# Decoder block on Trainium2: the quantised feed-forward layer in three regions instead of eight

## Chip, cores and metric

The kernel runs on one core of one Trainium2 chip. The metric is the device time of one execution in microseconds.

## The reference, cut to what matters

The program is a decoder of twelve sub-layers, each followed by x = layernorm(x + f(x)), on x of 8 samples x 256 tokens x 256 features. The change lies in one of them, the sixth (L1_ffn), and nowhere else:

```python
def _L1_ffn_ref(x, w_gate, w_up, w_down):          # w_gate, w_up: 768 x 256; w_down: 256 x 768
    x = act_qdq(x)                                  # 16 bits, one scale for the whole tensor
    up = act_qdq(x @ lpbq_dequant(w_up).T)          # weights: 4 bits, one scale per 32 values
    gate = act_qdq(x @ lpbq_dequant(w_gate).T)
    sig = fixed_qdq_u16(jax.nn.sigmoid(gate))
    gate = act_qdq(gate * sig)
    o = act_qdq(gate * up)
    return o @ lpbq_dequant(w_down).T
```

act_qdq divides by a scale (largest absolute value of the whole tensor / 32767), rounds and multiplies again. So each act_qdq needs the whole of its input before it can begin. All arithmetic is float32.

## The kernel before

The stages of the decoder are built by phase functions; phase_quantised is this layer. Everything stays in SBUF: x_all (all tokens), ug = up and gate (each 128 partitions x 6 chunks x 2048 tokens), the transposed weights wug (w_up, w_gate) and wd (w_down).

A *region* is a block of programs, one per engine, that wait on each other by semaphores only; region() ends with a barrier of all engines and clears the semaphores. A Fori loop repeats the same region. link (Chain) makes the next DVE instruction wait for the one in front.

1. quantise_weights (one region): the three weights are loaded; DVE takes the maximum of x (L2007) for the scale sx, and then quantises each weight in six operations (L2014 to L2019); PE transposes it in 12 pieces (L2032), ScalarE copies the pieces out of PSUM.
2. up_and_gate (Fori, four passes of 512 tokens, a region each): DVE quantises the tokens (L1818, L1820), PE transposes them (L1832), ScalarE copies them (L1846), and then PE makes 12 *units*, one per chunk of 128 features of up and of gate: two matmuls of 128x512 per unit (L1839) into a ring of four banks of PSUM. ScalarE copies a unit out (L1849), and DVE takes its largest absolute value (L1824).
3. gate_products (one region). A Scale makes one scale out of the maxima: PE transposes a column (L1795), DVE reduces it (L1804), PE broadcasts it (L1797), DVE makes scale and inverse (L1806, L1807). Four follow one another: su and sg (up, gate), s2, so. Rounding is done by *raising*: multiply by the inverse and add ROUND = 1.5 * 2^23 (ScalarE, L1916), then subtract ROUND and multiply by the scale (DVE L1885, L1897; for up POOL, L1940). First loop, for each of six chunks of gate: raise, lower, tanh (L1928), raise its sigmoid (L1930), lower it (L1861), product (L1862), maximum (L1864); up is raised beside it. Second loop, again by chunk: raise and lower gate (L1897), product with up (odd chunks DVE L1902, even ones POOL L1945), maximum (L1893).
4. down (Fori, two passes of four samples, a region each): DVE copies x of the samples to x[s] (L1958), quantises the products (L1962, L1964), PE multiplies with w_down (L1981, 12 matmuls per sample), DVE adds x and normalises (norm_dve: L234 to L241, with POOL's power of -1/2, L249), and copies the result back to x_all (L1972).

in_order runs generators by the places that they yield and so fixes each engine's instruction order; straight runs one generator from end to end.

## Time and profile before

| | |
|---|---|
| Time, median of 3 runs | 2431.7 us (2427.06 to 2431.85) |
| Profiled execution: time / span | 2429.67 us / 2427.9 us |
| Busy share of the span | PE 79%, DVE 55%, ACT 39%, POOL 17% |
| Layer: first stage with up and gate | 152.1 us |
| Layer: gate_products | 101.3 us |
| Layer: down, both passes | 66.7 us |

Busy time is not time on the path: with barriers between regions, a stretch is as long as its longest chain. The granted clock is TensorE's, as a share of 2.4 GHz; 0.50 is its low level, 1.2 GHz. "idle before <- X" in a row says how long the engine was idle and whose work ended that.

### The profile page before, as it was taken

To read this page: it belongs to the slowest core of one execution; us is meant where nothing else is said; L and a number is where in the kernel's file an instruction comes from. 1 tells how busy PE (TensorE), PEld (TensorE's weight loads), DVE (VectorE), ACT (ScalarE), POOL (GpSimd) and SP (SyncE) were. 2 spreads that over 40 slices of the span, in tenths; PEclk is the share of its full clock that TensorE was granted. 3 is DMA by queue.
4 is the path that set the end of the run, shared out by engine and by line. 5 is a ranking of instruction groups with operands and counts; after the bars stand their busy time and mean duration, and the time that the engine had idled before them with its cause. 6 is when DMAs were issued, how large, how long until landed. Compare 5 with 4: busy or idle time off the path is not lost. (4 is left out here: it accounts for less than half of the span.)

```text
span 2427.9 us, 34921 instructions
## 1 busy us (share of the span) xinstructions
PE 1907.2 (79%) x13155; PEld 1390.7 (57%) x13155; DVE 1343.5 (55%) x2867; ACT 940.4 (39%) x2583; POOL 407.5 (17%) x390
## 2 busy tenths in 40 slices
PE   7788787878887585045999899999998788886891
PEld 3555576767666332034567786568775666665560
DVE  6788744444354534873474542664626479457445
ACT  2122242423342124600372831564624852862232
POOL 0344410000000000413352000340001002003005
PEclk9999989998999687567999999899999899899895
DMA  5000055050500100003000000000002201001334
GB/s 177 1 0 1 1 205 206 1 206 1 206 1 1 39 0 0 0 1 115 1 2 10 9 1 1 1 1 1 1 2 60 71 17 36 1 1 35 121 107 117
DMA packets 66714, 106.73 MB, mean 44 GB/s; under 512 B 13792, under 2 KB 48823, under 8 KB 66551
## 3 DMA queue, kind: packets, MB, share of 16 engines
q1 hardware_dynamic: 63194, 96.04, 11.8%
q0 software_dynamic: 3072, 8.39, 1.1%
q8 instruction: 104, 1.70, 0.3%
q14 instruction: 56, 0.46, 0.1%
q10 hardware_dynamic: 288, 0.13, 0.0%
HBM read 52.20 MB, written 52.35 MB: 43 GB/s over the span
## 5 line engine op out<-in xcount | busy, mean ns | idle before, releaser
L587 ACT ACTIVATE second_P<-banks,second_most 128x120 f32<-128x120 f32 (+2 forms) x512 | 193.3, 418 | 34.7 <-DVE second_most L625 29.8
L609 POOL TENSOR_TENSOR second_P<-second_P,second_ri 128x256 f32<-128x256 f32 (+1 forms) x128 | 102.7, 828 | 184.9 <-DVE second_ri L630 184.7
L625 DVE TENSOR_REDUCE second_most<-banks 128x2 f32<-128x256 f32 (+1 forms) x192 | 104.1, 584 | 52.6 <-PE banks L513 52.5
L625 DVE TENSOR_REDUCE third_most<-banks 128x2 f32<-128x512 f32 x128 | 81.1, 684 | 90.6 <-PE banks L501 90.4
L587 ACT ACTIVATE third_P<-banks,third_most 128x256 f32<-128x256 f32 x256 | 118.4, 492 | 15.3 <-DVE third_most L625 15.3
L1774 POOL TENSOR_TENSOR sq_out<-S,q 128x512 f32<-128x512 f32 x64 | 90.5, 1421 | 182.3 <-ACT S L1756 182.3
L587 ACT ACTIVATION_READ_ACCUMULATOR second_P<-banks,second_most 128x1 f32 x512 | 118.4, 233 | 0.0
L501 PE MATMUL banks<-second_kT,second_qT 16*128 16x120 f32 (+2 forms) x1024 | 99.6, 323 | 1.3 <-issue 1.1
L208 ACT ACTIVATE second_P<-banks 128x512 f32<-128x512 f32 x24 | 14.5, 603 | 220.8 <-PE banks L199 154.5
L249 POOL TENSOR_TENSOR first_rstd<-first_mv,minus_half 128x2 f32<-128x2 f32 x32 | 22.5, 702 | 460.5 <-DVE first_mv L237 460.5
L527 PE MATMUL banks<-ident,second_P 128*128 128x128 f32 (+1 forms) x640 | 97.2, 298 | 0.0
L1706 PE MATMUL banks<-work,minus_same_block 128*128 128x512 f32 x128 | 71.9, 645 | 32.2 <-DVE work L1663 32.2
L1756 ACT ACTIVATE S<-work 128x512 f32<-128x512 f32 x64 | 40.4, 631 | 145.3 <-DVE work L1671 145.3
L1795 PE MATMUL banks<-ident,gmax 128*1 128x128 f32 x5 | 1.7, 331 | 108.2 <-DVE gmax L1890 51.7
L527 PEld LDWEIGHTS banks<-ident,second_P 128*128 128x128 f32 (+1 forms) x640 | 77.1, 151 | 11.6 <-issue 11.4
L593 ACT ACTIVATE second_PT<-banks 128x512 f32<-128x512 f32 (+1 forms) x96 | 59.4, 625 | 62.2 <-PE banks L527 62.2
L527 PE MATMUL banks<-ident,third_P 128*128 128x128 f32 x512 | 81.0, 317 | 0.0
L635 DVE COPY second_PT<-banks 128x512 f32<-128x512 f32 (+1 forms) x96 | 66.1, 688 | 25.0 <-PE banks L527 23.9
L501 PEld LDWEIGHTS banks<-second_kT,second_qT 16*128 16x128 f32 x1024 | 66.8, 191 | 22.3 <-issue 17.4
L527 PEld LDWEIGHTS banks<-ident,third_P 128*128 128x128 f32 x512 | 69.8, 166 | 11.1 <-issue 11.1
L249 POOL TENSOR_TENSOR second_rstd<-second_mv,minus_half 128x2 f32<-128x2 f32 x24 | 16.6, 692 | 344.4 <-DVE second_mv L237 344.4
L1709 PEld LDWEIGHTS banks<-v,spread 128*128 128x128 f32 x256 | 52.0, 203 | 37.7 <-issue 33.7
(464 smaller groups left out, 4787.0 us busy)
## 6 DMA issues: line engine op xcount, KB each, us to landing
rows<-zero_rows SPq DMA_DIRECT2D x4, 9728.0 KB, 30.6
xr<-rows SPq DMA_DIRECT2D x47, 128.0 KB, 2.0
rows<-yr SPq DMA_DIRECT2D x47, 128.0 KB, 1.7
first_mask_u<-in_mask SPq DMA_DIRECT2D x16, 240.0 KB, 2.9
first_maskT_u<-in_maskT SPq DMA_DIRECT2D x8, 480.0 KB, 6.1
xT_all<-in_xT SPq DMA_DIRECT2D x4, 512.0 KB, 6.3
x_all<-in_x SPq DMA_DIRECT2D x1, 2048.0 KB, 14.1
f<-in_w2f SPq DMA_DIRECT2D x2, 1024.0 KB, 9.3
```

Source lines behind the costliest of these rows:

```text
L249: pool.tensor_tensor(b.rstd[s][:, :], b.mv[s][:, :, 1], b.minus_half[:, :], ALU.pow)\
L501: last = pe.matmul(ps[:, bank, cols], lhsT=qT[row(j, DH), c, t * P:(t + 1) * P], rhs=kT[row(j, DH), c, 0:cols.stop - cols.start], start=(n ...
L527: last = pe.transpose(ps[0:ks, bank, to:to + P], b.P[s][:, bank, lo:lo + ks], b.ident[:, :])
L587: act.activation(b.P[s][:, at_j, cols], ps[:, at_j, cols], ACT.Exp, bias=b.most[s][:, at_j, n * TILES + t:n * TILES + t + 1], accum_out=b. ...
L593: act.activation(b.PT[s][0:ks, 0:banks, :], ps[0:ks, 0:banks, :], ACT.Copy).then_inc(g(L + "_pT", s), 1)
L609: pool.tensor_tensor(exps, exps, b.ri[s][:, t, head:head + 2].unsqueeze(2) .to_broadcast([P, 2, cols.stop - cols.start]), ALU.mult).then_i ...
L625: dve.tensor_reduce(dst, src, X, ALU.max, negate=True).then_inc(g(L + "_mx", s), 1)
L635: dve.tensor_copy(b.PT[s][0:ks, 1, :], ps[0:ks, 1, :]).then_inc(g(L + "_pT2", s), 1)
L1706: pe.matmul(b.pst[:, bank, :], lhsT=b.minus_same_block[:, :], rhs=b.work[:, c, :], start=True, stop=False, skip_group_check=True)
L1709: last = pe.matmul(b.pst[:, bank, m * SEQ:(m + 1) * SEQ], lhsT=b.spread[:, 2 * i + m, :], rhs=at(b.v0, h, n), start=False, stop=True, skip ...
L1756: act.activation(b.S[:, h, 2 * i:2 * i + 2, :], two(b.work[:, c, :]), ACT.Tanh)\
L1774: pool.tensor_tensor(two(b.sq_out[:, c, :]), b.S[:, h, 2 * i:2 * i + 2, :], wide(at(b.q0, h, n)), ALU.mult).then_inc(g("s_q", n), 1)
```

## The change

- quantise_weights is gone as a function; its work stands in up_and_gate, which is now one region over all 2048 tokens. The units run over all of up (24, by tokens and chunk) and then all of gate. The instruction order of each engine is written out: tokens(i) is the quantisation and transposition of 512 tokens, weights(n) that of w_up, w_gate, w_down. The ring of units has three banks, as two banks serve tokens and three the weights.
- The scale su is made in that region, after the first six units of gate. ScalarE raises up between copies of gate's units, in pairs; POOL lowers it there.
- gate_products no longer holds su or up's quantisation. In the second loop DVE subtracts ROUND and multiplies with up in one operation; s2's scale is left out of the products and put into the scale and inverse of so (two further DVE operations on one column). POOL has no work there.
- down is one region over eight samples with four sets of buffers. It reads and writes x_all in place, without copies; ScalarE raises, DVE lowers. The order on DVE is given by in_order: quantisation of sample n at place 6n, its normalisation at 6n + 9.

```diff
-POOL_PRODUCTS, DVE_PRODUCTS = (0, 2, 4), (1, 3, 5)
+XT = 4
+X_BANKS, WEIGHT_BANK, UNIT_BANKS = 2, 2, 3
...
+    def dve(self, dve, link, unit=None):
 
         g, b, n, c = self.g, self.b, self.name, self.col
         dve.wait_ge(g(n + "_row"), 1)
-        dve.tensor_reduce(b.gone[0:1, c:c + 1], b.pst[0:1, self.col, 0:P], X, ALU.max).then_inc(g(n + "_one"), 1)
+        dve.tensor_reduce(b.gone[0:1, c:c + 1], b.pst[0:1, self.bank, 0:P], X, ALU.max).then_inc(g(n + "_one"), 1)
         dve.wait_ge(g(n + "_all"), 1)
-        link(dve.tensor_scalar(b.scale[:, c:c + 1], b.pst[:, self.col, P:P + 1], 1.0 / QMAX, 1e-12, ALU.mult, ALU.max))
+        largest = b.pst[:, self.bank, P:P + 1]
+        if unit is not None:
+            link(dve.tensor_scalar(b.scale[:, c:c + 1], largest, unit, None, ALU.mult))
+            largest = b.scale[:, c:c + 1]
...
+            link(dve.tensor_scalar(b.inv[:, c:c + 1], b.inv[:, c:c + 1], unit, None, ALU.mult))
+
+
+def up_and_gate(nc, g, b, block):
+
+    sx, su = Scale(g, b, "sx", 6, 0), Scale(g, b, "su", 1, 0)
+    units = [(w, i, m) for w in range(2) for i in range(XT) for m in range(FC)]
+    half = len(units) // 2
...
+        def tokens(i):
+            q = b.xq[:, i * XT:(i + 1) * XT, :]
+            link(dve.tensor_scalar(q, b.x_all[:, i * XT:(i + 1) * XT, :], b.inv[:, 6:7], ROUND, ALU.mult, ALU.add))
+            dve.tensor_scalar(q, q, -ROUND, b.scale[:, 6:7], ALU.add, ALU.mult).then_inc(g("xq"), 1)
...
+        def largest(n):
+            w, i, m = units[n]
             dve.wait_ge(g("ug_copy"), n + 1)
-            dve.tensor_reduce(b.umax[:, w, m, bass.ds(i, 1)], b.ug[w][:, m, bass.ds(i * 512, 512)], X, ALU.max,
+            dve.tensor_reduce(b.umax[:, w, m, i:i + 1], b.ug[w][:, m, i * 512:(i + 1) * 512], X, ALU.max,
                               apply_absolute_value=True).then_inc(g("ug_max"), 1)
+
+        dve.memset(b.raise_round[:, 0:1], ROUND).then_inc(g("rounds"), 1)
+        dve.memset(b.raise_round[:, 1:2], ROUND + 32768.0).then_inc(g("rounds"), 1)
+        dve.tensor_reduce(b.gmax[:, 6:7], b.x_all[:, :, :], XY, ALU.max, apply_absolute_value=True)\
+           .then_inc(g("sx_max"), 1)
+        sx.dve(dve, link)
+        tokens(0)
+        weights(0)
+        tokens(1)
+        weights(1)
+        tokens(2)
+        tokens(3)
+        for n in range(half):
+            largest(n)
+        dve.wait_ge(g("ug_max"), half)
+        dve.tensor_reduce(b.gmax[:, 1:2], b.umax[:, 0, :, :], XY, ALU.max).then_inc(g("su_max"), 1)
+        su.dve(dve, link)
+        dve.nop().then_inc(g("scales"), 1)
+        weights(2)
+        for n in range(half, len(units)):
+            largest(n)
...
+        def products(first):
+            for n in range(first, first + FC):
...
+                if n >= UNIT_BANKS:
+                    pe.wait_ge(g("ug_copy"), n - UNIT_BANKS + 1)
...
+        sx.pe(pe)
+        tokens(0)
+        weights(0)
+        tokens(1)
+        pe.wait_ge(g("wqT"), 3)
+        products(0)
+        tokens(2)
+        products(FC)
+        weights(1)
+        tokens(3)
+        products(2 * FC)
+        pe.wait_ge(g("xqT"), XT)
+        products(3 * FC)
+        pe.wait_ge(g("wqT"), 6)
+        products(half)
+        su.pe(pe)
+        products(half + FC)
+        weights(2)
+        products(half + 2 * FC)
+        products(half + 3 * FC)
...
+        def copies(first, raised=()):
+            for n in range(first, first + FC):
+                w, i, m = units[n]
+                act.wait_ge(g("ug"), n + 1)
+                act.activation(b.ug[w][:, m, i * 512:(i + 1) * 512], b.pst[:, 5 + n % UNIT_BANKS, :], ACT.Copy)\
+                   .then_inc(g("ug_copy"), 1)
+                if n - first < len(raised):
+                    if n == first:
+                        act.wait_ge(g("scales"), 1)
+                        act.wait_ge(g("rounds"), 2)
+                    m = raised[n - first]
+                    act.activation(b.ug[0][:, m, :], b.ug[0][:, m, :], ACT.Identity, scale=b.inv[:, 1:2],
+                                   bias=b.raise_round[:, 0:1]).then_inc(g("up_up"), 1)
+        tokens(0)
+        weights(0)
+        tokens(1)
+        copies(0)
+        tokens(2)
+        copies(FC)
+        weights(1)
+        tokens(3)
+        copies(2 * FC)
+        copies(3 * FC)
+        copies(half)
+        copies(half + FC, (0, 1))
+        weights(2)
+        copies(half + 2 * FC, (2, 3))
+        copies(half + 3 * FC, (4, 5))
+    @block.gpsimd
+    def _(pool):
+        for m in range(FC):
+            pool.wait_ge(g("up_up"), m + 1)
+            pool.tensor_scalar(b.ug[0][:, m, :], b.ug[0][:, m, :], -ROUND, b.scale[:, 1:2], ALU.add, ALU.mult)\
+                .then_inc(g("uq"), 1)
...
-        su.dve(dve, link)
...
-        largest = lambda m: link(dve.tensor_reduce(b.fmax[:, 1, m:m + 1], gate[:, m, :], X, ALU.max,
-                                                   apply_absolute_value=True))
         for m in range(FC):
             dve.wait_ge(g("gate_up"), FC + m + 1)
-            dve.tensor_scalar(gate[:, m, :], gate[:, m, :], -ROUND, b.scale[:, 3:4], ALU.add, ALU.mult)\
-               .then_inc(g("g3"), 1)
-            if m in DVE_PRODUCTS:
-                dve.wait_ge(g("g3"), m + 1)
-                dve.wait_ge(g("uq"), m + 1)
-                link(dve.tensor_tensor(gate[:, m, :], gate[:, m, :], up[:, m, :], ALU.mult))
-                largest(m)
-        for n, m in enumerate(POOL_PRODUCTS):
-            dve.wait_ge(g("product"), n + 1)
-            largest(m)
+            link(dve.scalar_tensor_tensor(gate[:, m, :], gate[:, m, :], -ROUND, up[:, m, :], ALU.add, ALU.mult))
+            link(dve.tensor_reduce(b.fmax[:, 1, m:m + 1], gate[:, m, :], X, ALU.max, apply_absolute_value=True))
         dve.tensor_reduce(b.gmax[:, 4:5], b.fmax[:, 1, :], X, ALU.max).then_inc(g("so_max"), 1)
-        so.dve(dve, link)
+        so.dve(dve, link, b.scale[:, 3:4])
...
-            raised(up, m, 1, "up_up")
...
-        for m in POOL_PRODUCTS:
-            pool.wait_ge(g("g3"), m + 1)
-            pool.wait_ge(g("uq"), m + 1)
-            pool.tensor_tensor(gate[:, m, :], gate[:, m, :], up[:, m, :], ALU.mult).then_inc(g("product"), 1)
...
+    @block.scalar
+    def _(act):
+        for n in range(NB):
+            s, gn = sample(n)
+            if gn.turn:
+                act.wait_ge(g("L1f_out", s), gn.at("L1f_out", 0))
+            act.activation(b.oq[s][:, :, :], b.ug[1][:, :, n * SEQ:(n + 1) * SEQ], ACT.Identity, scale=b.inv[:, 4:5],
+                           bias=b.raise_round[:, 0:1]).then_inc(g("raised", s), 1)
     @block.vector
     def _(dve):
         link = Chain(dve, g("dve_chain"))
-        for s in range(DOWN):
-            for t in range(TILES):
-                dve.tensor_copy(b.x[s][:, t, :], b.x_all[:, bass.ds((i * DOWN + s) * TILES + t, 1), :]
-                                .rearrange("p a n -> p (a n)")).then_inc(g("x_in", s), 1)
-        for s in range(DOWN):
-            o = b.oq[s]
-            link(dve.tensor_scalar(o[:, :, :], b.ug[1][:, :, bass.ds((i * DOWN + s) * SEQ, SEQ)], b.inv[:, 4:5],
-                                   ROUND, ALU.mult, ALU.add))
-            dve.tensor_scalar(o[:, :, :], o[:, :, :], -ROUND, b.scale[:, 4:5], ALU.add, ALU.mult)\
+        def whole(n):
+            s, gn = sample(n)
+            yield 6 * n
+            dve.wait_ge(g("raised", s), gn.at("raised", 1))
+            dve.tensor_scalar(b.oq[s][:, :, :], b.oq[s][:, :, :], -ROUND, b.scale[:, 4:5], ALU.add, ALU.mult)\
                .then_inc(g("oq", s), 1)
-        for s in range(DOWN):
-            dve.wait_ge(g("x_in", s), TILES)
-            straight(norm_dve(dve, link, Sample(g, s, 0), b, s, "L1f", 0, 0))
-        for s in range(DOWN):
-            dve.wait_ge(g("L1f_x", s), TILES)
-            for t in range(TILES):
-                dve.tensor_copy(b.x_all[:, bass.ds((i * DOWN + s) * TILES + t, 1), :].rearrange("p a n -> p (a n)"),
-                                b.x[s][:, t, :]).then_inc(g("x_out", s), 1)
+        in_order([whole(n) for n in range(NB)] +
+                 [norm_dve(dve, link, sample(n)[1], b, n % DOWN, "L1f", 0, 6 * n + 9) for n in range(NB)])
...
-
-            region(nc, lambda g, block: quantise_weights(nc, g, b, block))
-            with nc.Fori(0, 4) as i:
-                region(nc, lambda g, block: up_and_gate(nc, g, b, block, i))
+            b.xq, b.xqT = sbi("xq", [P, NB * TILES, D]), sbi("xqT", [P, DC, TOKENS])
+
+            region(nc, lambda g, block: up_and_gate(nc, g, b, block))
...
-        with nc.Fori(0, NB // DOWN) as i:
-            region(nc, lambda g, block: down(nc, g, b, block, i))
+        region(nc, lambda g, block: down(nc, g, b, block))
```

## Rows read from the trace of the kernel before

**Rows 1.** The page of the profile, its head.
```profile
span 2427.9 us, 34921 instructions
```

**Rows 2.** Windows view: stretch, its length, busy us of PE, PEld, DVE, ACT, POOL, granted clock, DMA.
```profile
796.70:948.81 152.11, 107.55 (x263) 52.80 (x263) 64.39 (x78) 38.70 (x70) 0.00 (x0) 0.80 0.05 16
...
949.83:1051.09 101.26, 3.13 (x12) 1.89 (x12) 85.74 (x57) 58.76 (x30) 35.59 (x9) 0.51 0.00 0
...
1052.48:1119.20 66.72, 47.21 (x192) 39.97 (x192) 43.00 (x112) 0.00 (x0) 5.53 (x8) 0.81 0.00 0
```

**Rows 3.** Timeline, first stage and first pass: start us, us, engine, line, operation, idle before.
```profile
802.96 1.75 DVE L2014 TENSOR_REDUCE wsc<-wnat 128x48 f32<-128x1536 f32 x1
...
810.06 2.82 PE L2032 MATMUL banks<-ident,wnat 128*128 128x128 f32 x12 [7.53 <-DVE wnat L2019]
...
828.70 0.75 DVE L1818 TENSOR_SCALAR xq<-x_all,inv 128x1024 f32 x1 [4.79 <-PEq L2069]
...
830.29 1.97 PE L1832 MATMUL banks<-ident,xq 128*128 128x128 f32 x8 [3.51 <-DVE xq L1820]
...
859.01 0.76 DVE L1818 TENSOR_SCALAR xq<-x_all,inv 128x1024 f32 x1 [1.44 <-PEq L2069]
```

**Rows 4.** Timeline of ScalarE and DVE, first and last pass.
```profile
836.92 0.60 ACT L1849 ACTIVATE up<-banks 128x512 f32 x1 [3.60 <-PE banks L1839]
...
855.78 0.60 ACT L1849 ACTIVATE gate<-banks 128x512 f32 x1 [1.12 <-PE banks L1839]
...
947.27 0.60 ACT L1849 ACTIVATE gate<-banks 128x512 f32 x1 [1.12 <-PE banks L1839]
...
948.12 0.69 DVE L1824 TENSOR_REDUCE umax<-gate  x1 [1.14 <-ACT gate L1849]
```

**Rows 5.** Timeline of gate_products.
```profile
952.74 4.08 ACT L1916 ACTIVATE gate<-gate,raise_round,inv 128x2048 f32<-128x2048 f32 x2 [4.87 <-DVEq L1882]
...
968.49 1.23 DVE L1861 TENSOR_SCALAR sig<-sig 128x2048 f32<-128x2048 f32 x1 [0.61 <-ACT sig L1930]
...
1003.72 0.16 DVE L1890 TENSOR_REDUCE gmax<-fmax 128x1 f32<-128x6 f32 x1
...
1007.87 1.29 DVE L1897 TENSOR_SCALAR gate<-gate,scale 128x2048 f32<-128x2048 f32 x1 [2.22 <-ACT gate L1916]
...
1032.23 5.47 POOL L1945 TENSOR_TENSOR gate<-gate,up 128x2048 f32<-128x2048 f32 x1 [5.87 <-DVE gate L1897]
...
1033.38 6.46 DVE L1902 TENSOR_TENSOR gate<-gate,up 128x2048 f32<-128x2048 f32 x1
...
1049.16 0.16 DVE L1907 TENSOR_REDUCE gmax<-fmax 128x1 f32<-128x6 f32 x1
```

**Rows 6.** Timeline of w_down, first region.
```profile
1056.22 23.61 PE L1981 MATMUL banks<-wd,quantised_oq 128*128 128x256 f32 x96 [5.52 <-DVE quantised_oq L1964]
...
1064.40 0.69 DVE L234 TENSOR_TENSOR quantised_r<-banks,quantised_x 128x512 f32<-128x512 f32 x1 [2.29 <-PE banks L1981]
...
1079.94 0.69 DVE L234 TENSOR_TENSOR quantised_r<-banks,quantised_x 128x512 f32<-128x512 f32 x1 [1.68 <-PE banks L1981]
...
1083.36 1.70 DVE L1972 COPY x_all<-quantised_x 128x256 f32 x8
```

**Rows 7.** Groups by line, the layer: busy us, mean ns, idle before.
```profile
L1916 ACT ACTIVATE up<-up,raise_round,inv 128x2048 f32<-128x2048 f32 x6 | 12.5, 2079 | 0.0
...
L1862 DVE SCALAR_TENSOR_TENSOR gate<-sig,gate 128x2048 f32<-128x2048 f32 x6 | 13.8, 2293 | 0.2
...
L1940 POOL TENSOR_SCALAR up<-up,scale 128x2048 f32<-128x2048 f32 x6 | 20.1, 3357 | 188.5 <-ACT up L1916 188.5
...
L1964 DVE TENSOR_SCALAR quantised_oq<-quantised_oq,scale 128x1536 f32<-128x1536 f32 x8 | 8.2, 1019 | 0.3
```

**Rows 8.** Windows view: inside one pass, and a busy stretch of the next stage.
```profile
837.00:857.60 20.60, 18.67 (x44) 7.98 (x42) 8.23 (x12) 7.08 (x12) 0.00 (x0) 1.00 0.00 0
...
1212.00:1273.00 61.00, 56.39 (x700) 37.59 (x702) 43.87 (x104) 46.69 (x185) 33.29 (x42) 1.00 0.01 2
```

More of the change, by code:

```diff
@@ L1827, in _, with tokens @@
+        dve.nop().then_inc(g("scales"), 1)
+        weights(2)
+        for n in range(half, len(units)):
+            largest(n)
     @block.tensor
     def _(pe):
-        pe.wait_ge(g("xq"), 1)
-        for c in range(DC):
-            for t in range(T4):
-                last = pe.transpose(b.pst[:, c, t * P:(t + 1) * P], b.xq[:, t, c * P:(c + 1) * P], b.ident[:, :])
-        last.then_inc(g("xqt"), 1)
-        pe.wait_ge(g("xqT"), 1)
-        for n, (w, m) in enumerate(units):
-            if n >= 4:
-                pe.wait_ge(g("ug_copy"), n - 3)
-            for c in range(DC):
-                last = pe.matmul(b.pst[:, 2 + n % 4, :], lhsT=b.wug[w][:, c, m * P:(m + 1) * P],
-                                 rhs=b.xqT[:, c, :], start=(c == 0), stop=(c == DC - 1), skip_group_check=True)
-            last.then_inc(g("ug"), 1)
+        def tokens(i):
+            pe.wait_ge(g("xq"), i + 1)
+            if i >= 1:
+                pe.wait_ge(g("xqT"), i)
+            for c in range(DC):
+                for t in range(XT):
+                    last = pe.transpose(b.pst[:, c, t * P:(t + 1) * P], b.xq[:, i * XT + t, c * P:(c + 1) * P],
+                                        b.ident[:, :])
+            last.then_inc(g("xqt"), 1)
@@ new lines, in weights @@
+        def weights(n):
+            pe.wait_ge(g("wq"), n + 1)
+            if n >= 1:
+                pe.wait_ge(g("wqT"), 3 * n)
+            for k in range(12):
+                a, c = (k // 2, k % 2) if n < 2 else (k // 6, k % 6)
+                last = pe.transpose(b.pst[:, WEIGHT_BANK + k // 4, (k % 4) * P:(k % 4 + 1) * P],
+                                    b.wnat[n][:, a, c * P:(c + 1) * P], b.ident[:, :])
+                if k % 4 == 3:
+                    last.then_inc(g("wqt"), 1)
@@ new lines, in products @@
+        def products(first):
[3 more added lines that the diff above has]
+                    pe.wait_ge(g("ug_copy"), n - UNIT_BANKS + 1)
+                for c in range(DC):
+                    last = pe.matmul(b.pst[:, 5 + n % UNIT_BANKS, :], lhsT=b.wug[w][:, c, m * P:(m + 1) * P],
+                                     rhs=b.xqT[:, c, i * 512:(i + 1) * 512], start=(c == 0), stop=(c == DC - 1),
+                                     skip_group_check=True)
+                last.then_inc(g("ug"), 1)
@@ L1844, in _, with tokens @@
     def _(act):
[L1845 to L1850 removed]
+        def tokens(i):
+            act.wait_ge(g("xqt"), i + 1)
+            act.activation(b.xqT[:, :, i * 512:(i + 1) * 512], b.pst[:, 0:X_BANKS, :], ACT.Copy).then_inc(g("xqT"), 1)
@@ new lines, in weights @@
+        def weights(n):
+            for q in range(3):
+                act.wait_ge(g("wqt"), 3 * n + q + 1)
+                bank = b.pst[:, WEIGHT_BANK + q, :]
+                if n < 2:
+                    dst = b.wug[n][:, :, q * 2 * P:(q + 1) * 2 * P].rearrange("p c (a o) -> p a c o", a=2)
+                    ins = act.activation(dst, bank.rearrange("p (a c o) -> p a c o", a=2, c=2), ACT.Copy)
+                else:
+                    for j in range(4):
+                        k = 4 * q + j
+                        ins = act.activation(b.wd[:, k % 6, (k // 6) * P:(k // 6 + 1) * P],
+                                             bank[:, j * P:(j + 1) * P], ACT.Copy)
+                ins.then_inc(g("wqT"), 1)
@@ L1869, in _ @@
     def _(pe):
-        for sc in (su, sg, s2, so):
+        for sc in (sg, s2, so):
             sc.pe(pe)
@@ L1930, in _, with down @@
             act.activation(s, s, ACT.Identity, scale=32768.0, bias=up_by(1)).then_inc(g("sig_up"), 1)
[L1931 removed]
         act.wait_ge(g("scales"), 2)
         for m in range(FC):
[L1934 to L1951 removed]
+            raised(m, 3)
+DOWN = 4
+def down(nc, g, b, block):
+    sample = lambda n: (n % DOWN, Sample(g, n, n // DOWN))
+    @block.scalar
[6 more added lines that the diff above has]
+                           bias=b.raise_round[:, 0:1]).then_inc(g("raised", s), 1)
     @block.vector
@@ L2056 @@
+        for n in range(NB):
+            s, gn = sample(n)
+            straight(norm_pool(pool, gn, b, s, "L1f", 0))
 class Buffers:
```

131 lines of the change are left out of this document (33 added, 98 removed).

## The prediction, made before the change ran

> **What bounds the kernel now.** The page gives the span, 2427.9 us [rows 1]. Its chain of work that ended last lies in the last stage, so it can't price a change in the middle; the quantised layer has to be read by itself. I cut it with the windows view at its region borders [rows 2]: 152.1 us from the weights' quantisation to the last product of up and gate, 101.3 us of gate_products, 66.7 us of w_down; with the borders some 323 us, 13% of the span. The reader should see that no engine fills any of the three: PE 107.6 of 152.1 us, DVE 85.7 of 101.3, PE 47.2 of 66.7. Regions follow one another through barriers, so every microsecond of a region's longest chain is a microsecond of the kernel. The timeline then gives each chain [rows 3 to 6].
>
> In the first stage PE waits for DVE: one weight takes 7.1 us on DVE (802.96 to 810.06) before PE gets 12 transposes [rows 3]. The products begin only near 833. Then each of four passes of about 30.3 us is bound by PE: copies come every 1.715 us (836.92 to 855.78 is 11 units), with 0.60 us of copy in them [rows 4]. 12 units are 20.6 us; the other 10 us of a pass are border, xq, transposes, copy and a first unit at the low clock (ScalarE waited 3.60 us for it, not 1.1) [rows 4].
>
> In gate_products the first loop is set by ScalarE (DVE idles 0.61 us per chunk for it), the second by DVE, which POOL's product slows: TENSOR_TENSOR takes 6.46 us beside POOL's 5.47 us one [rows 5]. In w_down PE is the bound inside a region, 5.18 us per sample (1064.40 to 1079.94 is three), and idles while DVE copies x and quantises in front and normalises behind, twice [rows 6].
>
> **Part 1: one region for weights, up and gate.** The maximum and sx stay, so the scale is there at 802.96 again [rows 3]. Then tokens(0) costs DVE 1.6 us (828.70 to 830.29) [rows 3] and weights(0) 7.1 us: 811.6. PE's 12 transposes take 2.8 us and tokens(1)'s eight 2.0 us at the low clock [rows 3]; ScalarE's three copies of 0.60 us end inside that. Products start at 816.4.
>
> From here PE should be the chain; nothing in front of it is late. w_gate's quantisation ends on DVE near 820, tokens(3) near 823, and PE wants them near 828 and later. Its work: 48 units of 1.715 us, 82.3 us. Transposes of tokens(2), tokens(3), weights(1) and weights(2), at the high clock half of 2.0, 2.0, 2.8 and 2.8 us: 4.8 us. The su scale holds PE from its transpose to its broadcast product: the whole scale chain, with two DVE operations behind it, is 1.93 us (1003.72 to 1007.87 less the 2.22 idle) [rows 5]; I take 1.0, bounds 0.5 and 1.9. Clock: one low unit costs 3.60 less 1.72, 1.9 us [rows 4]; PE comes from 4.8 us of unbroken transposes, so I take 1.0, with bounds 0 and 3.8 (twice, should the su gap cost a second rise). Sum 89.1: PE ends at 905.5. Behind the last product a copy and a maximum follow, 1.5 us (947.27 to 948.81) plus 0.1: 907.1. Gain 948.8 less 907.1, 41.7 us.
>
> What is hidden there, and by what. A unit needs ScalarE 0.60 us and DVE about 0.7 us of 1.715 [rows 4]. With three banks instead of four, PE needs the copy of three units back: about 2.6 us of slack. The six raises of up, 2.08 us each [rows 7], now stand between copies. Let PE resume behind su at 0: a unit is ready at 1.7, ScalarE does two pairs of copy and raise in 5.4 us and a third copy in 0.6, to 7.7; PE asks for that third bank again five units in, at 8.6. No stall, 0.9 us to spare. If that cover is gone, all six raises lie on PE's path, 12.5 us. weights(2) on DVE ends at 0.4 + 7.1 = 7.5 and is wanted at six units, 10.3: 2.8 us of cover; the maxima queued behind it catch up at 0.7 against 1.715 us per unit. ScalarE's last raise ends some 3.1 us before PE's last product (the same two pairs, counted in the last six units), and POOL's last subtraction, 3.36 us [rows 7], 0.3 us behind it, still 1.3 us inside the region.
>
> Row first: while POOL's operation with two inputs ran, DVE's TENSOR_TENSOR took 6.46 us, and ended 2.1 us after POOL's end at 1037.70 [rows 5]; bounds for such a meeting are 0 and one POOL operation. POOL's first two subtractions now meet weights(2), at worst two of them, 6.7 us, against 2.8 us of cover: 3.9 us. I take 0: the first starts 4.4 us after PE resumed and the second 7.1, when weights(2) is nearly done, so at most the first is in the way, and the cover holds that.
>
> The Trainium skill (SBUF — State Buffer, Who interferes with whom) calls the port pair shared by DVE and GpSimd an exclusive lock, also against DVE operations with one tensor input in the two-port mode; by that rule the tensor_scalar of weights(2) would wait too, and the sum would be up to 3.9 us longer instead of unchanged. The rows on the two TENSOR_TENSORs agree with it; for tensor_scalar beside this POOL operation no row here shows it.
>
> **Part 2: gate_products.** su is gone from the front: 949.83 to 952.7 was 2.9 us [rows 2, 5]; one scale costs 1.8 to 1.93, so -1.0. First loop: ScalarE loses one 2.08 us operation of four per chunk, so DVE sets the pace; four idles of 0.61 us go [rows 5]: -2.3. Second loop: 43.5 us from the scale to 1049.16 become 2.2 us for the first raise and six times SCALAR_TENSOR_TENSOR 2.29 + 0.03 us [rows 7] and TENSOR_REDUCE 2.33 us (four of them fill 1039.84 to 1049.16 [rows 5]), 27.9: 30.1, so -13.4 (the scale is ready at 1005.65, 2.22 before 1007.87). ScalarE's raises come every 2 us against 4.6 and stay ahead. There is no POOL work left to meet. The so scale gains two small DVE operations, +0.4 (each under 0.2). Gain 16.3 us, bounds 14 and 17.
>
> **Part 3: w_down in one region.** Sixteen copies in and sixteen out go. In front of PE stand a raise on ScalarE of width 1536 (not in the trace; between 0.60 us at 512 and 2.08 us at 2048, linearly 1.6) and DVE's 1.02 us (L1964) [rows 4, 7]: PE starts 2.75 us after the region. First sample 8.2 us (1056.22 to 1064.40, low clock at first), seven more at 5.18 us, 36.3 us, then 3.4 us of normalising (1079.94 to the copies at 1083.36) [rows 6]: 50.7 us instead of 66.7, gain 16.0 us. DVE per sample: 3.4 us of normalising with POOL's wait in it, and 1.05 us to quantise the sample after next, 4.5 us against PE's 5.18 us. The cover is 0.6 us; gone by x, PE is x late per sample, eight times. Bounds: 0 and +4 us.
>
> **Sum.** 41.7 + 16.3 + 16.0 = 74.0 us. The profiled execution took 2429.7 us (span 2427.9), so 2355.7; the median of the three runs is 2.0 us higher. I forecast 2357.5 us.
>
> **Rivals.**
> - *ScalarE holds PE.* The raises between copies, and weights(2)'s copies with them, reach PE through the ring of three banks. For it: only 0.9 us of slack, estimated. Against: 0.60 of 1.715 us is all a unit asks. Price up to 12.5 us: 2370.
> - *DVE becomes the bound of w_down, or late in weights(2).* For it: 0.6 us of cover, and POOL's meeting above. Price 4 + 3.9 us: 2365.
> - *The clock rises sooner.* PE works almost without a gap; both bounds at their low ends and tokens(1) at the high clock give 2.5 us: 2355.
> - *Slower: the merged stream gets the low clock.* Place: the 48 products. Price 1.715 us per unit, 82.3 us for all; with the gain of 74.0 that is 2440, and it decides against the change from the 44th low unit on. For it: the layer's mean was 0.80, 0.51 and 0.81 [rows 2], and no pass kept PE busy over 25 us. Against: the granted clock was 1.00 in 837 to 857.6, and 1.00 over 61 us with PE busy for 56.4 of them [rows 8]; low stretches follow idle PE. The Trainium skill (TensorE: Matmul & The Clock Gate) also warns of a clock seen stuck low; no row here shows that.
> - *The change doesn't do what it says*: the borders are gone, but the unrolled code waits for its instructions instead. Passes two to four run the first one's code again and are not shorter: (949.83 - 859.01) / 3 = 30.27 us against 859.01 - 828.70 = 30.31 [rows 2, 3]. So I price a fetch at near 0; for as much as the first pass could have hidden, half a us on each of six stretches, 3 us: 2360.
>
> **How the numbers follow.** Forecast, within 2353 to 2362: 0.68. Clock sooner, below 2353: 0.08. DVE late: 0.09. ScalarE holds PE: 0.09. Several stalls together, up to 2400: 0.03 (unrolled code alone stays inside the forecast). Clock low: 0.03. The range, 2350 to 2368, leaves out the clock case, half of ScalarE's and what lies beyond: under 2 in 10. Under 0.2% (4.9 us) either way a measurement can't tell from no change: faster 0.96, same 0.01, slower 0.03.
>
> **What would show it.** Copies of units every 1.72 us from about 817 to 905 with a granted clock near 1.00, and only three interruptions of 1 to 2.4 us and one of 1 us; the next region's first DVE operation near 908. No DVE operation of the gate region over 2.3 us, and that region some 85 us long. PE unbroken over eight samples in w_down, 41 to 45 us. I am wrong if PE idles between products while ScalarE raises up, if the window of the products has a clock under 0.9, or if PE waits for oq in w_down.

## The result, and the profile after

The kernel after takes 2353.9 us (median of 4 runs, 2352.0 to 2359.3), the kernel before beside it 2429.4 us (4 runs, 2425.3 to 2431.9): a ratio of 0.969, 95% interval 0.966 to 0.971, 75.5 us by the medians. Forecast were 2357.5 us, 2350 to 2368, and 74.0 us of gain. The profiled execution took 2352.0 us.

The page of the profile after, its head and the busy times, against [rows 1]:

```profile
span 2350.2 us, 34546 instructions
...
PE 1889.3 (80%) x13155; PEld 1381.3 (59%) x13155; DVE 1318.0 (56%) x2826; ACT 952.4 (41%) x2591; POOL 384.2 (16%) x387
```

As before, the layer has to be read by itself. Marks on DVE's timeline cut it into four stretches that exist in both kernels: from the maximum of x to the first maximum that the next region takes (of up and gate before, of gate after, at 907.45); to the maximum of the gated values; to that of the products; and to POOL's first memset of the next stage. All else in the span is the last column.

| us | weights, up, gate | first loop | second loop | scale, w_down, border | layer | rest of the span |
|---|---|---|---|---|---|---|
| before | 153.12 | 53.86 | 45.44 | 71.09 | 323.51 | 2104.4 |
| after | 109.99 | 49.91 | 32.04 | 54.92 | 246.86 | 2103.3 |
| gain | 43.1 | 3.9 | 13.4 | 16.2 | 76.7 | 1.1 |

Nearly all of the gain is in the layer. The last column differs by several us from kernel to kernel without any edit there (2099.7 to 2115.3 over all that follow), so small edits are judged by the layer's columns, not by the total. The columns vary too, in what the clock touches: the kernel after, run again (changed_again below), had 110.65, 49.92, 32.03 and 55.23, 247.8 us in all: 0.66 more in the first column and 1.0 in all. A difference of that size between two profiled executions shows nothing by itself.

**The merged region.** Timeline of PE after; a number in brackets is the idle time before the group and who ended it. It answers to [rows 3]:

```profile
805.28 1.97 PE L1884 MATMUL banks<-ident,xq 128*128 128x128 f32 x8 [2.03 <-DVE xq L1835]
812.23 2.82 PE L1894 MATMUL banks<-ident,wnat 128*128 128x128 f32 x12 [4.98 <-DVE wnat L1847]
814.85 1.82 PE L1884 MATMUL banks<-ident,xq 128*128 128x128 f32 x8
816.51 10.46 PE L1905 MATMUL banks<-xqT,wup 128*128 128x512 f32 x24
...
871.71 0.38 PE L1798 MATMUL banks<-gone,ones 1*128 1x1 f32 x2 [0.37 <-DVE gone L1805]
872.02 10.57 PE L1905 MATMUL banks<-xqT,wgate 128*128 128x512 f32 x24
883.03 1.53 PE L1894 MATMUL banks<-ident,wnat 128*128 128x128 f32 x12 [0.45 <-DVE wnat L1847]
884.40 20.77 PE L1905 MATMUL banks<-xqT,wgate 128*128 128x512 f32 x48
```

PE waits for DVE until 812.23, and from there to the last product at 905.17 only 0.37 us (the scale of up) and 0.45 us (weights(2)) of idle are left. Two groups of the kernel before, its first and its last products, say where the 43.1 us come from:

```profile
833.38 11.99 PE L1839 MATMUL banks<-xqT,wup 128*128 128x512 f32 x24 [1.11 <-ACT xqT L1846]
...
936.69 10.46 PE L1839 MATMUL banks<-xqT,wgate 128*128 128x512 f32 x24
```

The products began 36.6 us after the maximum of x and begin now after 19.05: 17.6 us. From the first to the end of the last it was 113.8 us and is now 88.7: 25.1 us, what stood between the products of four passes. The other 0.4 us are behind the last product. Timeline of ScalarE after, which answers to [rows 4]:

```profile
818.42 0.60 ACT L1955 ACTIVATE up<-banks 128x512 f32<-128x512 f32 x1 [0.69 <-PE banks L1905]
820.14 0.60 ACT L1955 ACTIVATE up<-banks 128x512 f32<-128x512 f32 x1 [1.12 <-PE banks L1905]
...
874.04 0.60 ACT L1955 ACTIVATE gate<-banks 128x512 f32<-128x512 f32 x1 [2.17 <-PE banks L1905]
874.53 2.08 ACT L1963 ACTIVATE up<-up,raise_round,inv 128x2048 f32<-128x2048 f32 x1
...
877.00 2.09 ACT L1963 ACTIVATE up<-up,raise_round,inv 128x2048 f32<-128x2048 f32 x1
...
880.91 0.60 ACT L1955 ACTIVATE gate<-banks 128x512 f32<-128x512 f32 x1 [0.84 <-PE banks L1905]
...
905.20 0.60 ACT L1955 ACTIVATE gate<-banks 128x512 f32<-128x512 f32 x1 [1.12 <-PE banks L1905]
```

The first unit is already a short one (1.91 us from PE's start to its copy), and the copies follow at 1.72 us. After two raises ScalarE waits for PE again by 880.91: the raises lie in its own idle time.

**gate_products and w_down.** Timeline after, in order of time, which answers to [rows 5, 6]:

```profile
961.52 2.29 DVE L2029 SCALAR_TENSOR_TENSOR gate<-gate,up 128x2048 f32<-128x2048 f32 x1 [2.22 <-ACT gate L2040]
963.84 2.29 DVE L2030 TENSOR_REDUCE fmax<-gate 128x1 f32<-128x2048 f32 x1
...
992.89 6.34 ACT L2073 ACTIVATE quantised_oq<-gate,raise_round,inv 128x1536 f32<-128x1536 f32 x4 [21.48 <-PEq L2123]
...
995.67 44.21 PE L2099 MATMUL banks<-wd,quantised_oq 128*128 128x256 f32 x192 [4.73 <-DVE quantised_oq L2084]
...
1003.65 0.69 DVE L234 TENSOR_TENSOR quantised_r<-banks,x_all 128x512 f32<-128x512 f32 x1 [6.48 <-PE banks L2099]
1008.83 0.69 DVE L234 TENSOR_TENSOR quantised_r<-banks,x_all 128x512 f32<-128x512 f32 x1 [0.72 <-PE banks L2099]
...
1039.91 0.69 DVE L234 TENSOR_TENSOR quantised_r<-banks,x_all 128x512 f32<-128x512 f32 x1 [1.67 <-PE banks L2099]
```

The second loop is now 2.32 us for each of twelve operations, none over 2.29 us long, where [rows 5] had one of 6.46. In w_down PE runs 192 matmuls without a gap, and DVE waits for it 0.72 to 0.74 us in each sample between the first and the last (1.67 in the last, where it has nothing more to quantise).

**The clock.** Windows after: stretch, its length, busy us of PE, PEld, DVE, ACT, POOL, granted clock, DMA. It answers to [rows 2, 8]:

```profile
816.50:906.50 90.00, 87.85 (x237) 40.74 (x235) 48.85 (x65) 46.26 (x72) 12.07 (x6) 1.00 0.00 0
811.90:816.50 4.60, 4.27 (x20) 4.27 (x21) 4.46 (x7) 1.79 (x3) 0.00 (x0) 0.51 0.00 0
...
995.70:1001.00 5.30, 5.30 (x13) 4.24 (x14) 1.02 (x1) 3.54 (x3) 0.00 (x0) 0.52 0.01 3
1001.00:1039.90 38.90, 38.88 (x181) 33.88 (x179) 23.78 (x62) 6.67 (x4) 4.85 (x7) 1.00 0.00 1
```

All the products of the merged region have the full clock, 2.4 GHz; the low level, 1.2 GHz, covers the transposes ahead of them and, in this execution, the first 5.3 us of w_down.

### The profile page after: what moved, and what is told of

It is laid out like the page before. It is cut to its first block and busy times, and to the rows that moved or that the text cites. A ratio compares the mean times of both kernels' runs of the same rounds, so it can differ in the third digit from the quotient of the medians.

```text
span 2350.2 us, 34546 instructions
## 1 busy us (share of the span) xinstructions
PE 1889.3 (80%) x13155; PEld 1381.3 (59%) x13155; DVE 1318.0 (56%) x2826; ACT 952.4 (41%) x2591; POOL 384.2 (16%) x387
## 5 line engine op out<-in xcount | busy, mean ns | idle before, releaser
L593 ACT ACTIVATE third_PT<-banks 128x1024 f32<-128x1024 f32 x64 | 66.1, 1035 | 17.0 <-PE banks L527 16.7
```

The lines of the kernel that those rows point to most:

```text
L593: act.activation(b.PT[s][0:ks, 0:banks, :], ps[0:ks, 0:banks, :], ACT.Copy).then_inc(g(L + "_pT", s), 1)
```

## The experiments

**1 and 2. Each part alone.** e1 puts only the new w_down into the kernel before, e2 only the new second loop (SCALAR_TENSOR_TENSOR in place of DVE's subtraction and the product on DVE or POOL; up is still raised in the first loop, up and gate keep their four passes).

```diff
 e1
-        with nc.Fori(0, NB // DOWN) as i:
-            region(nc, lambda g, block: down(nc, g, b, block, i))
+        region(nc, lambda g, block: down(nc, g, b, block))
...
 e2
-            dve.tensor_scalar(gate[:, m, :], gate[:, m, :], -ROUND, b.scale[:, 3:4], ALU.add, ALU.mult)\
-               .then_inc(g("g3"), 1)
...
+            dve.wait_ge(g("uq"), m + 1)
+            link(dve.scalar_tensor_tensor(gate[:, m, :], gate[:, m, :], -ROUND, up[:, m, :], ALU.add, ALU.mult))
```

> The kernel before, with only w_down in one region of eight samples, in place, raised on ScalarE. Theory (the three parts are independent, each worth its own chain): 16.0 us faster than before, w_down's window 50.5 us instead of 66.7. Rival (the gain of the parts depends on the high clock that the long product stream leaves behind): clearly less than 16 us, as here the products still run in four passes.

> The kernel before, with only the second loop of gate_products changed: DVE subtracts and multiplies with up in one operation, POOL's products are gone, the scale goes into so. up is still raised in the first loop. Theory: 13.4 us less in the second loop, 0.4 us more for so's scale: 13.0 us faster. Rival (the second loop was bound by POOL's own rate, and up's subtraction on POOL is late): under 10 us, with DVE waiting for up at the loop's start.

e1: 2416.7 us against 2434.9, ratio 0.993 (0.991 to 0.996); layer 323.5 to 305.9, all of it in the last stretch, 71.1 to 53.5. e2: 2417.2 us, ratio 0.993 (0.991 to 0.996); second loop 45.4 to 32.0. The layer of e2 is 310.3 us, 13.2 less; that its median is 17.7 us below the kernel before lies in the rest of the span. The second loop gives alone the 13.4 us that it gives in the whole change. w_down gives 17.6 us alone and 16.2 there: 0.9 of the difference is its first sample, 7.05 us in e1 and 7.98 after, which varies without an edit (experiment 10), and 0.4 are the two small operations of so, which e1 has not. So neither part pays for another. Part 1 was not run alone; what it gives is read from the first column.

**3. What of the second loop was POOL.** Kernel before, with POOL's products done on DVE and nothing fused; one run.

```diff
-        for n, m in enumerate(POOL_PRODUCTS):
-            dve.wait_ge(g("product"), n + 1)
...
+            dve.wait_ge(g("uq"), m + 1)
+            link(dve.tensor_tensor(gate[:, m, :], gate[:, m, :], up[:, m, :], ALU.mult))
             largest(m)
```

> The kernel before, with all six products of the second loop on DVE as TENSOR_TENSOR and nothing fused; POOL has no product. It splits the 13.4 us. Theory: each chunk is 1.29 + 2.29 + 2.29 us with small gaps, 5.96, the loop 2.2 + 35.8 = 38.0 us instead of 43.5, so 5.5 us of the gain are the meetings with POOL and 8 us the operation saved by fusing. Rival (POOL's share relieved DVE): the loop gets longer, by up to three products less what POOL covered, some 3 us.

2418.7 us; second loop 45.44 to 39.97. Giving DVE more work made it 5.5 us shorter. DVE's timeline in e3, one chunk:

```profile
1009.97 1.29 DVE L1897 TENSOR_SCALAR gate<-gate,scale 128x2048 f32<-128x2048 f32 x1
1011.29 2.29 DVE L1899 TENSOR_TENSOR gate<-gate,up 128x2048 f32<-128x2048 f32 x1
1013.61 2.29 DVE L1893 TENSOR_REDUCE fmax<-gate 128x1 f32<-128x2048 f32 x1
```

The product with two inputs takes 2.29 us with POOL silent, 6.46 beside it [rows 5]. Of the 13.4 us, 7.9 are the subtraction that the fused operation saves, six times 1.32, and 5.5 are what the meetings with POOL cost, less what POOL took over. The kernel before had three meetings: two TENSOR_TENSORs of 6.46 and 6.47 us, and, ahead of them, one TENSOR_SCALAR with one input, 4.99 us instead of 1.29. They cost 12.0 us, against 7.0 for the three products that DVE was spared: 5.1 of the 5.5. The rows of the meeting with the TENSOR_SCALAR, POOL and DVE in the kernel before:

```profile
1009.24 4.52 POOL L1945 TENSOR_TENSOR gate<-gate,up 128x2048 f32<-128x2048 f32 x1 [6.03 <-DVE gate L1897]
...
1009.85 4.99 DVE L1897 TENSOR_SCALAR gate<-gate,scale 128x2048 f32<-128x2048 f32 x1 [0.70 <-ACT gate L1916]
```

**4. The order of the front.** The kernel after, with all three weights quantised and transposed ahead of the first product, and ahead of the tokens.

```diff
-        tokens(0)
-        weights(0)
-        tokens(1)
-        weights(1)
-        tokens(2)
-        tokens(3)
+        for k in range(3):
+            weights(k)
+        for k in range(XT):
+            tokens(k)
...
```

> The changed kernel, with w_gate's and w_down's quantisation, transposes and copies moved in front of the first product; the region stays one. Theory (part of the gain is that DVE quantises behind PE's stream): products start 13 us later than in the changed kernel, the stream loses 3 us of transposes and 0.5 us of waiting, so the region is about 10 us longer, up to 11.5 with one unit at the low clock. Rival (the gain is the four borders alone): within 3 us of the changed kernel.

2362.8 us; first stretch 109.99 to 123.02, 13.0 us longer where 10 to 11.5 were expected; one run. The products start 34.7 us after the maximum of x instead of 19.05 (+15.6; 13 expected, 1.20 of the difference is PE waiting for ScalarE's copy of the tokens), the stream is 2.8 us shorter for two weights' transposes, 0.45 for the wait at weights(2), and its first unit 0.7 longer, which the kernel after shows too when run again (0.6, experiment 12). So of the 17.6 us that the products start earlier, 12 to 13 depend on weights(1) and weights(2) lying under the products; the rival of the borders alone, within 3 us, is excluded.

**5. The ring.** One bank less; one run.

```diff
-X_BANKS, WEIGHT_BANK, UNIT_BANKS = 2, 2, 3
+X_BANKS, WEIGHT_BANK, UNIT_BANKS = 2, 2, 2
```

> The changed kernel with a ring of two banks for the units instead of three. Theory (three banks are enough because ScalarE's raises leave 0.9 us to spare): with two, PE waits 0.6 us once per pair of raises, three times, so the region is about 2 us longer; no wait where nothing is raised. Rival (ScalarE is nowhere near PE's path): no change in the region's 109.1 us.

2356.3 us; first stretch +1.46. PE's timeline in e5:

```profile
877.38 3.70 PE L1905 MATMUL banks<-xqT,wgate 128*128 128x512 f32 x8 [0.47 <-ACT gate L1955]
...
889.73 10.57 PE L1905 MATMUL banks<-xqT,wgate 128*128 128x512 f32 x24 [0.47 <-ACT gate L1955]
900.77 3.70 PE L1905 MATMUL banks<-xqT,wgate 128*128 128x512 f32 x8 [0.47 <-ACT gate L1955]
```

One wait of 0.47 us for each pair of raises, as the theory places them. With three banks there is none. By ScalarE's copies a pair costs 0.73 us (its copies span 7.60 us, 871.80 to 879.40, against 6.87 after, 874.04 to 880.91), three of them 2.2; the 0.45 us at weights(2) are gone in exchange.

**6. The clock at the start of the products.** PE is made to wait for the last of x's four quantised pieces before the first product; one run.

```diff
         pe.wait_ge(g("wqT"), 3)
+        pe.wait_ge(g("xq"), 4)
         products(0)
```

> The changed kernel, where PE waits in front of the first product until DVE has quantised the last tokens. It idles some 6.9 us there. Theory (the first unit ran at the high clock because PE came from unbroken transposes; a low unit costs 1.9 us): region 6.9 + 1.9 = 8.8 us longer, the first unit's copy 3.6 us behind the first matmul instead of 1.9. Rival (the clock was high for another reason, and stays so): 6.9 us longer.

2362.8 us; first stretch +8.7. PE's timeline in e6 and two windows of it:

```profile
827.85 12.04 PE L1905 MATMUL banks<-xqT,wup 128*128 128x512 f32 x24 [6.97 <-DVE xq L1835]
```

```profile
827.00:831.00 4.00, 3.15 (x4) 1.51 (x5) 0.71 (x1) 0.00 (x0) 0.00 (x0) 0.51 0.00 0
831.00:840.00 9.00, 9.00 (x24) 4.03 (x23) 3.43 (x5) 3.06 (x6) 0.00 (x0) 1.00 0.01 2
```

Six units take 12.04 us instead of 10.46: 6.97 us of idle, then 1.6 us of low clock, 8.6 of the 8.7. The expected price of the low clock was 1.9 us. The kernel before paid such a price in every pass: its first six units took 11.99 to 12.66 us (11.99 above), 1.5 to 2.2 over 10.46. The kernel after pays it for the most part under its transposes.

**7. All six raises in a row.** One run.

```diff
-        copies(half + FC, (0, 1))
+        copies(half + FC, (0, 1, 2, 3, 4, 5))
         weights(2)
-        copies(half + 2 * FC, (2, 3))
-        copies(half + 3 * FC, (4, 5))
+        copies(half + 2 * FC)
+        copies(half + 3 * FC)
```

> The changed kernel, with all six raises of up between the copies of units 30 to 35 instead of in three pairs. Theory (ScalarE is covered only as long as its backlog stays inside the ring): ScalarE is at 17.3 us after PE's resumption when it reaches w_down's copies, and the copy of unit 36 comes at 20.1 where PE wants its bank at 16.9: PE waits about 3.2 us, once. Rival (each raise beyond the pairs costs its whole 2.08 us): 8 us. Second rival (ScalarE never matters): 0.

2358.7 us; first stretch +1.95, of which one wait is 1.80. PE's timeline in e7:

```profile
892.01 15.72 PE L1905 MATMUL banks<-xqT,wgate 128*128 128x512 f32 x36 [1.80 <-ACT gate L1955]
```

The mechanism holds; the size, 1.8 for 3.2 us, is smaller for the most part because a raise and a copy come every 2.47 us (874.53 to 877.00 above), not every 2.68, the sum of their durations. So laying the raises in pairs is worth 2 us, and the 12.5 us that the prediction's rival priced are far away even without it.

**8. w_up in three pieces.** Each third of w_up is quantised, transposed and copied by itself, so that products start after two of them.

```diff
         tokens(0)
-        weights(0)
+        for q in range(3):
+            piece(q)
         tokens(1)
```

> The changed kernel, with w_up quantised, transposed and copied in three pieces of two chunks, so that the units of a piece can begin before the next is quantised. Theory (what stands in front of the first product is DVE's chain): products start about 5 us earlier; a first unit at the low clock takes 1.9 us of it back, so 3 to 5 us faster than the changed kernel. Rival (smaller operations cost more than the overlap gives, or tokens(1) becomes late): no gain.

2353.2 us, ratio 0.967 (0.962 to 0.971); first stretch 109.41, only 0.6 us shorter where 3 to 5 were expected, and no more than the kernel after differs from itself (0.66). The products do start 4.3 us earlier, but ScalarE's timeline in b1 shows what they start into:

```profile
818.47 0.60 ACT L1982 ACTIVATE up<-banks 128x512 f32<-128x512 f32 x1 [2.82 <-PE banks L1926]
820.85 0.60 ACT L1982 ACTIVATE up<-banks 128x512 f32<-128x512 f32 x1 [1.79 <-PE banks L1926]
```

The first product is at 814.81, so the first unit takes 3.66 us and the second 2.38, where 1.92 and 1.72 are the full clock: 2.4 us of low clock. Another 1.3 us are the last piece's transposes (0.44) and those of tokens(1) (0.87), which now interrupt the stream.

**9. The clamp of the gate on POOL.** DVE's first small operation per chunk (L1998) moves to POOL, and the gate is raised two chunks ahead; one run.

```diff
-        dve.wait_ge(g("sig_up"), m + 1)
-        s = b.sig[:, m % 2, :]
-        link(dve.tensor_scalar(s, s, -ROUND, 65535.0, ALU.add, ALU.min))
...
+        dve.wait_ge(g("sig_low"), m + 1)
...
```

> The changed kernel, where POOL limits the raised sigmoid to its range (DVE's TENSOR_SCALAR on sig goes) and DVE subtracts ROUND in the product; s2 takes the factor 1/65536; gate is lowered two chunks ahead instead of one. Theory (POOL's one-input operation of 2 us fits behind DVE's maximum, which it does not disturb, and otherwise waits for DVE's product): the pitch of the first loop falls from 7.1 to 5.9 to 6.5 us per chunk, the loop from 49.9 to 44 to 47 us. Rival (POOL and DVE block each other in every chunk, as in weights(2) of the changed kernel): no gain, or a loss of up to 2 us per chunk.

2353.0 us; first loop 49.91 to 47.48, 2.4 us, less than the 3 to 6 expected; the second is 0.4 longer for two small operations that s2's factor needs. DVE loses 1.2 us in each of six chunks, but it now waits 4.53 us for POOL at the start, and 0.28 and 1.23 at the end, since ScalarE's chain sets the pace. And one operation met POOL's, timeline of b2:

```profile
925.40 1.90 POOL L2064 TENSOR_SCALAR sig<-sig 128x2048 f32<-128x2048 f32 x1 [3.92 <-ACT sig L2054]
...
926.17 2.21 DVE L2016 TENSOR_SCALAR gate<-gate,scale 128x2048 f32<-128x2048 f32 x1
```

2.21 us instead of 1.29: it ends 1.08 us after POOL's end at 927.30.

**10. Spare matmuls.** PE works on nothing needed while it would wait: 17 matmuls in front and 3 ahead of w_down; one run.

```diff
+        spare(5)
         sx.pe(pe)
+        spare(3)
         tokens(0)
+        spare(9)
         weights(0)
...
```

> The changed kernel, with spare matmuls of 128x256 on PE where it idles in front of work: 5 behind the region's start, 3 behind the scale sx, 9 behind the transposes of tokens(0), 3 at the start of w_down's region. Nobody reads them. Theory (the clock is high only where PE has been busy just before): the transposes in front of the first product run in half the time, 2.3 us, the scale 0.3, and w_down's first sample loses 1.3 us: 3.9 us less in the layer. Rival (spare matmuls only delay PE's work, as the low clock is not what the front waits for): no change or 1 to 4 us longer.

2351.7 us. In w_down the first sample takes 6.57 us instead of 7.98. That looks like the 1.3 us expected, but it isn't shown to come from the spare matmuls. PE's whole w_down in b1, changed_again and b5, of which only b5 has spare matmuls there:

```profile
997.67 43.11 PE L2129 MATMUL banks<-wd,quantised_oq 128*128 128x256 f32 x192 [4.71 <-DVE quantised_oq L2114]
...
996.73 44.54 PE L2099 MATMUL banks<-wd,quantised_oq 128*128 128x256 f32 x192 [4.70 <-DVE quantised_oq L2084]
...
995.04 42.80 PE L2110 MATMUL banks<-wd,quantised_oq 128*128 128x256 f32 x192
```

Eight kernels with this w_down and without spare matmuls there have first samples of 6.89 (b1), 6.92 (e7), 7.06 (e6), 7.19 (e5), 7.32 (b2), 7.98 (after) and 8.3 us (e4 and changed_again), with 5.18 for each later one: the clock rises at another moment from execution to execution. b5's 6.57 is 0.3 us below the lowest of them, and b4 below, with the same three spare matmuls, has 6.89. In front the stretch is only 0.5 us shorter, expected were 2.6, and that too is within the 0.66 by which the kernel after differs from itself. PE's timeline and windows in b5:

```profile
812.00 1.95 PE L1894 MATMUL banks<-ident,wnat 128*128 128x128 f32 x12 [1.97 <-DVE wnat L1847]
```

```profile
803.00:812.00 9.00, 6.49 (x34) 5.18 (x33) 8.67 (x11) 1.02 (x1) 0.00 (x0) 1.00 0.30 109
812.00:817.00 5.00, 5.00 (x23) 4.21 (x24) 4.86 (x6) 2.71 (x4) 0.00 (x0) 0.66 0.02 3
```

The clock was up until the spare work ran out 1.97 us before the weight; then the low level came in the middle of the transposes. They took 1.95 us instead of 2.82, so the products started 1.0 us earlier, and the first unit lost 0.5 of it again (2.38 us to its copy).

**11 and 12. All three together, and the change again.** b4 holds the edits of 8, 9 and 10, with the spare matmuls laid between the pieces; changed_again is the kernel after, unedited, on the same chip.

```diff
...
+        spare(3)
+        piece(0)
+        spare(5)
+        piece(1)
+        pe.wait_ge(g("wqT"), 1)
+        products(0, 2)
+        piece(2)
...
```

> The changed kernel with w_up in three pieces, the spare matmuls (5, 3, 3 and 5 in front of the products, 3 in w_down) and the clamp on POOL. Theory (the pieces won 4.3 us at the first product and lost most of it to two units at the low clock): with the clock kept high the front is 4 us shorter than the changed kernel's, w_down 1.3 us, the first loop 3 to 6 us: 8 to 11 us in all, about 2343 us. Rival (the units starve for another reason): front as in the kernel with the pieces alone, 0.6 us.

> The changed kernel itself once more, as the partner of the combined kernel on the same chip. Both theories: 2354 us, within 3 us; layer 246.9 us within 1.5 us.

b4: 2351.0 us (5 runs, 2341.5 to 2358.9), ratio 0.966 (0.964 to 0.968). changed_again: 2353.6 us (5 runs, 2347.3 to 2357.5), ratio 0.968 (0.967 to 0.970). The layer is 241.5 us against 247.8, 6.4 us less: first stretch 107.3 against 110.7, first loop 47.7 against 49.9, last stretch 54.1 against 55.2. Against the first execution of the kernel after, 246.9 us, it is 5.4 us less. In b4 the first unit is at the full clock, PE's timeline, and in changed_again it is not:

```profile
811.98 3.60 PE L1926 MATMUL banks<-xqT,wup 128*128 128x512 f32 x8
...
824.35 1.09 PE L1898 MATMUL banks<-ident,xq 128*128 128x128 f32 x8 [0.59 <-DVE xq L1835]
```

```profile
816.98 11.07 PE L1905 MATMUL banks<-xqT,wup 128*128 128x512 f32 x24
```

b4's first two units take 3.60 us, b1's took 6.00, so the spare work laid into the gaps repairs what broke 8; the next wait, 0.59 us for DVE's tokens, stands behind it. changed_again is the same code as after and needs 11.07 us for six units where after needed 10.46: 0.6 of its 0.66 us. Expected were 8 to 11 us in all, and the layer gave 5.4 to 6.4, a miss: 2.7 to 3.4 in front of 4, 2.2 in the first loop of 3 to 6, and nothing that can be put down to the spare matmuls in w_down. The intervals of b4 and changed_again overlap: that b4 beats the change is shown in the layer, by one execution of each, and not in the time of the kernel.

## Why the prediction was right, and where it wasn't

**The cut.** The layer gained 76.7 us in the profiled executions, 74.0 were forecast: 43.1 against 41.7, then 17.3 for both loops against 16.7, and 16.2 against 15.6 (w_down less the two small operations of so). Experiments 1 and 2 show that the last two parts stand alone. Two small slips of the forecast's sums don't matter: 2355.7 and 2.0 make 2357.7, not 2357.5, and four idles of 0.61 us are 2.4, not 2.3.

**Part 1.** Products started 19.05 us after the maximum of x, forecast 19.7. From there to the last product it was 88.7 us, forecast 89.1: the units 1.91 for the first and 47 of 1.717, the transposes 4.6 (4.8 forecast), the scale of up 1.05 (1.0), the wait at weights(2) 0.45 (0). The last copy, maximum and border took 2.3 us (forecast 2.6). Two terms missed:
- *The low-clock unit*, 1.0 us, is 0 in this execution: the 1.91 us of the first unit are what a unit takes at the full clock behind tokens(2)'s transposes too (827.68 to its copy at 829.60). The clock rose under the transposes, and the gap at the scale of up cost no second rise. In changed_again, the same code, the term is 0.6 (experiment 12). So up to 0.6 of the 1.4 us by which this part beat its forecast is the luck of one execution. Experiments 6 and 8 show that the term exists, 1.6 and 2.4 us, when less work or none runs ahead of the products.
- *"I take 0"* for weights(2) missed. I had at most one of POOL's subtractions in the way; two were. Timeline of DVE and POOL after:

```profile
876.74 1.99 POOL L1986 TENSOR_SCALAR up<-up,scale 128x2048 f32<-128x2048 f32 x1 [81.54 <-ACT up L1963]
...
876.92 2.62 DVE L1846 TENSOR_SCALAR wnat<-wnat 128x1536 f32<-128x1536 f32 x1
...
879.20 2.18 POOL L1986 TENSOR_SCALAR up<-up,scale 128x2048 f32<-128x2048 f32 x1 [0.47 <-ACT up L1963]
...
879.58 3.40 DVE L1847 TENSOR_TENSOR wnat<-wnat,wsc 128x1536 f32<-128x1536 f32 x1
```

The two start 4.7 and 7.2 us after PE resumed at 872.02, as forecast (4.4 and 7.1). What failed is the next step: the first holds DVE's TENSOR_SCALAR until 878.73, and by those 1.7 us the TENSOR_TENSOR behind it, which would have started ahead of POOL's second, is moved behind it and loses 1.6 us again. weights(2) takes 10.3 us instead of 7.1, the whole cover of 2.8 us is gone and 0.45 us of PE with it. It stayed that cheap because POOL's subtraction took about 2 us here, not the 3.36 us of [rows 7], with which the forecast had counted its bound of 3.9 us. That also ended POOL's part at 903.73, 1.4 us ahead of PE's last product, where the forecast had it 0.3 us behind.

The Trainium skill (SBUF — State Buffer, Who interferes with whom) says that DVE's tensor_scalar, in its two-port mode, and GpSimd exclude each other for a whole instruction. The trace agrees: the tensor_scalar ended 0.81 us after POOL's end, near the 0.96 that it takes alone, and the one of experiment 9 1.08 us after it, near its 1.29. The prediction left this rule out of the sum, and it was the better guide. The kernel before showed it already: its TENSOR_SCALAR of 4.99 us (experiment 3) ended 1.08 us after POOL's two-input operation, a row that the prediction had not used when it spoke of the two TENSOR_TENSORs only.

The ring held by the slack it was given: experiment 5 shows 0.47 us per pair with one bank less. ScalarE never held PE.

**Part 2.** The second loop gave the 13.4 us forecast, to 0.1, and experiment 3 splits them. The front of the region and the first loop gave 3.9 us, 3.3 forecast; the pace there is 7.10 us per chunk, all DVE, 0.7 less than before where the forecast took 0.6 for each of four.

**Part 3.** PE started 2.78 us after the first raise (forecast 2.75 after the region), the first sample took 7.98 us (8.2; 6.9 to 8.3 in the other kernels), the seven others 36.26 (36.3), the tail 3.5 (3.4). A raise of width 1536 is 1.67 us, my estimate 1.6. The cover of 0.6 us per sample was 0.72 to 0.74.

**The rivals.** The merged stream at the low clock did not happen (1.00 in 90 us). The unrolled code showed no wait for instructions between products. Of the rival that the clock rises sooner, one of three terms came: the first unit was not at the low clock. tokens(1) was (1.82 us, at 0.51), and the scale of up took 1.05 us, not 0.5. About half of the 1.0 us was eaten by weights(2).

## What to carry to other kernels

Where regions follow one another through barriers, price each by its own chain, and write beside every engine off that chain how much cover it has; those few us of cover are where the forecast is weak. An operation of GpSimd that is newly laid beside DVE can cost DVE its whole length, and a second one if the delay moves DVE into it, so look for what DVE does at that moment: tensor_scalar and two-input operations were held here, maxima were not (0.69 us at 899.72 beside POOL's subtraction of 899.29, as everywhere). Start PE's long stream out of other PE work: an earlier start into a low clock (experiment 8) brings almost nothing. And before a gain of 1 us is put down to an edit, look at how far the same stretch varies in kernels that leave it alone: without that, experiment 10 reads as a success.

## What the runs showed of the hardware

A POOL operation with one tensor input held up a DVE TENSOR_SCALAR with one input completely (0.96 us became 2.62), just as it did a TENSOR_TENSOR with two (1.76 us became 3.40). An idle PE of 1.97 us ahead of 2 us of transposes was followed by the low clock (experiment 10), while the gap of 1.05 us at the scale of up, with small matmuls in it, left it at 1.00. The moment of the rise differs between executions of the same code: six units after the same transposes took 10.46 us and 11.07, and the first sample of the same w_down 6.89 to 8.32 us. On ScalarE the next operation starts some 0.1 us before the one before it is over in the records (2.08 us long, 1.99 apart), so a chain of them is shorter than the sum of its durations. And the part of the kernel that no edit touched varied between 2099.7 and 2115.3 us over the profiled executions of these kernels, more than experiments 5, 7, 8, 9 and 10 changed.
